# One group of silus, four decay buffers, B's blocks by an AND, and last columns kept in pairs in a Mamba layer kernel

**Profiler page.** The page is one execution under the profiler, slowest core; times in us unless marked ns, Lnnn a source line. Parts: engine busy times, 40 slices in busy tenths (PEclk is TensorE's granted clock), DMA queues, the critical chain, the costliest instruction groups (busy, mean ns, idle before and its releaser), DMA issues.

```text
span 3147.7 us, 61412 instructions; the slowest of 8 cores (3114.0 to 3147.7 us)
## 1 busy us (share of the span) xinstructions
PE 2272.5 (72%) x19847; PEld 1506.1 (48%) x20096; DVE 2451.6 (78%) x1337; ACT 2251.1 (72%) x2626; POOL 1825.7 (58%) x1416
## 2 busy tenths in 40 slices
PE   2667667777577777777657877777766888777768
PEld 2344444544354555555435544555534555455534
DVE  2777777788577888888758887888866888888866
ACT  4677677667477788778757787778846888788832
POOL 0743544444766555666695665665587666556552
PEclk9887887878789888998878998898887888989889
DMA  6578877765778778878858878787776788877774
GB/s 134 97 125 156 136 134 136 132 117 104 162 153 155 145 150 171 175 164 170 180 102 173 172 162 163 167 155 155 152 168 139 167 160 159 156 148 160 156 191 127
DMA packets 1113110, 474.21 MB, mean 151 GB/s; under 512 B 1049248, under 2 KB 1049504, under 8 KB 1112608
## 3 DMA queue, kind: packets, MB, share of 16 engines
q1 hardware_dynamic: 1090304, 394.17, 64.8%
q0 software_dynamic: 22496, 76.10, 10.0%
HBM read 207.74 MB, written 57.44 MB: 84 GB/s over the span
## 4 chain that ended last, share of the span: by engine, by line
ACT 27%; PE 23%; issue 17%; DVE 15%; DMA 11%; POOL 4%; SPq 2%; ACTq 1%; DVEq 0%; POOLq 0%
DVE hb L925 14%; PE pM_t L545 8%; DMA hT_c<-hb 4%; ACT dA_b L798 4%; ACT dA_a L798 4%; ACT dA_c L798 3%; ACT L798 3%; PE pY_t L530 3%; PE pX_b L510 3%; DMA hT_a<-hb 3%; ACT L761 2%; PE pY_t L538 2%; ACT L752 2%; ACT ut L761 2%; DMA xnT<-h_xnT 1%
## 5 line engine op out<-in xcount | busy, mean ns | idle before, releaser
L1035 POOL TENSOR_TENSOR hb<-hb,Cbc 128x1024 bf16<-128x1024 bf16 x256 | 544.5, 2128 | 177.8 <-DVE carry L932 122.0
L925 DVE TENSOR_TENSOR_SCAN hb<-dA_a,carry,pX_b 128x1024 bf16<-128x1024 f32 x128 | 298.7, 2333 | 105.5 <-ACT dA_a L798 60.6
L925 DVE TENSOR_TENSOR_SCAN hb<-dA_c,carry,pX_b 128x1024 bf16<-128x1024 f32 x128 | 298.6, 2333 | 95.9 <-ACT dA_c L798 57.6
L925 DVE TENSOR_TENSOR_SCAN hb<-dA_b,carry,pX_b 128x1024 bf16<-128x1024 f32 x128 | 298.6, 2333 | 87.2 <-ACT dA_b L798 51.8
L545 PE MATMUL pM_t<-xnT,wx 128*128 128x512 bf16 x961 | 309.7, 465 | 52.4 <-DMA xnT<-h_xnT 23.6
L925 DVE TENSOR_TENSOR_SCAN hb<-dA_a,carry,pX_a 128x1024 bf16<-128x1024 f32 x128 | 299.0, 2336 | 41.5 <-PE pX_a L510 15.6
L925 DVE TENSOR_TENSOR_SCAN hb<-dA_c,carry,pX_a 128x1024 bf16<-128x1024 f32 x128 | 298.9, 2335 | 40.0 <-DMA hT_c<-hb 15.2
L925 DVE TENSOR_TENSOR_SCAN hb<-dA_b,carry,pX_a 128x1024 bf16<-128x1024 f32 x128 | 299.1, 2336 | 30.0 <-PE pX_a L510 13.7
L510 PE MATMUL pX_b<-BD,dtuT_a 128*128 128x128 bf16 x2048 | 174.7, 234 | 170.6 <-DVE hb L925 170.6
L510 PE MATMUL pX_b<-BD,dtuT_b 128*128 128x128 bf16 x2048 | 175.1, 235 | 146.6 <-DVE hb L925 146.6
L545 PE MATMUL pM_t<-xnT,wz 128*128 128x512 bf16 x960 | 266.3, 412 | 11.8 <-ACT ff L813 7.3
(11 more groups left out here) (204 smaller groups left out, 6016.2 us busy)
## 6 DMA issues: line engine op xcount, KB each, us to landing
ygt<-h_yg SPq DMA_DIRECT2D x28, 512.0 KB, 4.8
xres<-x POOLq DMA_DIRECT2D x28, 512.0 KB, 7.7
wo_a<-h_WoU SPq DMA_DIRECT2D x25, 512.0 KB, 4.5
wo_b<-h_WoU SPq DMA_DIRECT2D x25, 512.0 KB, 5.5
wo_c<-h_WoU SPq DMA_DIRECT2D x25, 512.0 KB, 4.6
wo_d<-h_WoU SPq DMA_DIRECT2D x25, 512.0 KB, 4.5
wo_e<-h_WoU SPq DMA_DIRECT2D x25, 512.0 KB, 4.6
wo_f<-h_WoU SPq DMA_DIRECT2D x25, 512.0 KB, 4.3
```

The lines of the kernel that those rows point to most:

```text
L925: vector.tensor_tensor_scan(out=hb[:, hb_of(g), :], data0=dA[g % 3][:], data1=pXt[g % 2][:], initial=first, op0=ALU.mult, op1=ALU.add).the ...
L1035: gpsimd.tensor_tensor(out=h, in0=h, in1=Cbc[:, k, :], op=ALU.mult).then_inc(gH, 1)
```

**Starting point.**

| | value |
|---|---|
| median of 3 executions | 3147.52 us (3142.96 to 3199.62) |
| span of the profiled execution, slowest core | 3147.7 us (8 cores: 3114.0 to 3147.7) |
| TensorE busy | 2272.5 us (72%), mean granted clock 0.87 |
| VectorE busy | 2451.6 us (78%) |
| ScalarE busy | 2251.1 us (72%) |
| GpSimd busy | 1825.7 us (58%) |
| a scan, mean | 2.27 to 2.34 us, 1024 of them |
| scans waiting for transposes (`hT`) | 35.9 + 28.7 + 24.9 us |
| a decay exponential of 128x1024 | 1.14 us, 1024 of them |
| windows one to four, stretches 110:720, 780:1450, 1590:2250, 2350:3040 us, VectorE busy | 79%, 80%, 81%, 83% |
| stretch 1530:1590 us, at a turn of windows, VectorE busy | 66% |
| `BD L1007`, `CD L1015` on the chain of waits in 1600:1660 us | 11.1%, 7.3% |

**Computes.**

```python
xn = _layernorm(x, axis=-1)
x = x + attn_ref(xn, ...) + ffn_ref(xn, ...)

# attn_ref (Mamba): d_inner 2048, 16 states, conv over 4 tokens, dt rank 64
proj = einsum('bld,od->blo', x, W_in)
x_s, z, B_s, C_s, dt = split(proj)
x_s = silu(causal_conv(x_s, conv_w) + conv_b)
dt = softplus(einsum('blr,dr->bld', dt, W_dt) + b_dt)
A = -exp(A_log)
    h = exp(dt_t * A) * h + dt_t * b_t * u_t       # scan over tokens, 16 states per channel
    y = einsum('bdn,bn->bd', h, c_t)
y = (ys + u * D) * silu(z)
out = residual + einsum('bld,od->blo', y, W_out)
return layernorm(out) * ln_g + ln_b

# ffn_ref
return einsum('bsk,nk->bsn', x, CB) * (SCB / 127) + bias
```

**Modification.**

- ScalarE: the silu of z, the copy of y and the silu of u now stand in one place (n == 5) in the order z, y, u; the softplus of dt, the statistics and the evacuations are spread over other scans. `u` gets two buffers.
- `dA` and `hT` have four buffers instead of three, and the products with C follow five scans' issue instead of four (LAG 3 becomes 4).
- B's diagonal blocks are made by a bitwise AND of a mask (all ones on the diagonal) with B, each value held twice, on pairs of bf16 as int32. For all windows VectorE makes them, where GpSimd made those of windows two to four.
- The last columns of a batch of four states are kept by two reductions of two columns, each one scan later, instead of one of four columns right behind the fourth scan.
- GpSimd's order within a step is another, the output tile's parts move on TensorE, and the load of `xnT` at the turn is split in two halves and starts earlier.

```diff
...
 NT = 12
-NH = 3
-LAG = 3
+NH = 4
+NE = 4
+LAG = 4
...
-    nc = bass.Bass("TRN2", target_bir_lowering=False)
+    nc = bass.Bass("TRN2", target_bir_lowering=False, dynamic_dma_scratch_size=4096)
...
-        CB = [sb("CB_a", [128, NTB, NT + NS], BF16), sb("CB_b", [128, NTB, NT + NS], BF16)]
+        Ct = [sb("Ct_a", [128, NTB, NT], BF16), sb("Ct_b", [128, NTB, NT], BF16)]
+        Bt = [sb("Bt_a", [128, NTB, NS, 2], BF16), sb("Bt_b", [128, NTB, NS, 2], BF16)]
+        diagm = sb("diagm", [128, 128], mybir.dt.int16)
...
-        ut = sb("ut", [128, T], BF16)
+        ut = [sb("ut_a", [128, T], BF16), sb("ut_b", [128, T], BF16)]
...
-        dA = [sb("dA_" + c, [128, T], F32) for c in "abc"]
+        dA = [sb("dA_" + c, [128, T], F32) for c in "abcd"]
         hb = sb("hb", [128, 5, T], BF16)
-        hT = [sb("hT_" + c, [128, NTB, 128], BF16) for c in "abc"]
+        hT = [sb("hT_" + c, [128, NTB, 128], BF16) for c in "abcd"]
...
@@ -201,7 +205,9 @@
         def carry_of(g):
 
             j, n = g // NS % NJ, g % NS
-            return j * NS + n // 4 * 4 + hb_of(g) - n // 4 % 2
+            if n % 4 >= 2 and hb_of(g // 4 * 4 + 3) == 0:
+                return j * NS + n // 4 * 4 + 5 - n % 4
+            return j * NS + n
...
@@ -427,7 +433,15 @@
                         wz_load(s + 1)
                     if n == 9:
                         wz_keep(s + 1)
-                    if n == 10 and p < NSTEP:
+                    if n == 10 and j == NJ - 2 and s >= 0 and w + 1 < NW:
+
+                        sync.wait_ge(pZ, 2 * s + 4)
+                        sync.wait_ge(qXS[1], 16 * NTB * (w + 1))
+                        for h in range(2):
+                            hs = slice(h * 512, (h + 1) * 512)
+                            ws = slice((w + 1) * T + h * 512, (w + 1) * T + (h + 1) * 512)
+                            sync.dma_start(out=xnT[:, :, hs], in_=h_xnT[:, :, ws]).then_inc(qXW[h], 16)
+                    if n == 11 and p < NSTEP:
                         sync.wait_ge(gDTU, p + 1)
                         if p >= 2:
                             sync.wait_ge(pX, 16 * (p - 1))
@@ -436,11 +450,6 @@
                         wx_load(s + 3)
                     if n == 12 and kind2 == "z":
                         wz_load(s + 2)
...
                 if s % NJ == 0:
-                    if w == 0:
-                        tensor.wait_ge(vBD, n + 1)
-                    else:
-                        tensor.wait_ge(gBD, (w - 1) * NS + n + 1)
+                    tensor.wait_ge(vBD, w * NS + n + 1)
                 if g >= 2:
                     tensor.wait_ge(vS, g - 1)
...
-                            tensor.matmul(pYt[:, hs], ddiag[:, r, :], ut[:, hs], start=(r == 0), stop=False)
+                            tensor.matmul(pYt[:, hs], ddiag[:, r, :], ut[s % 2][:, hs], start=(r == 0), stop=False)
...
@@ -605,11 +611,13 @@
                         project(kind1, p1, 0, range(0, 6))
                     if n == 1 and kind1 is not None:
                         project(kind1, p1, 0, range(6, 8))
+                        if kind1 == "x" and p1 >= NJ:
+                            tensor.wait_ge(qXW[1], 16 * (p1 // NJ))
                         project(kind1, p1, 1, range(0, 4))
                     if n == 2 and kind1 is not None:
                         project(kind1, p1, 1, range(4, 8))
 
-                    if more and n == 4:
+                    if more and n == 3:
                         tensor.wait_ge(gK, p + 1)
                         tensor.wait_ge(aXS, 2 * p + 2)
                         for h in range(2):
@@ -619,7 +627,7 @@
                                 ins = tensor.matmul((M0, M1)[h], kdiag[:, k, :], xs[:, h * 512 + k:h * 512 + k + 512], start=(k == 0), stop=(k == 3))
                             ins.then_inc(pCV, 1)
 
-                    if more and n == 6:
+                    if more and n == 5:
                         tensor.wait_ge(aU, 2 * p + 2)
                         if pj == 0 and pw >= 1:
                             tensor.wait_ge(qDL, 16 * pw)
...
                         yt_wait(tensor, q // 2)
                         tensor.wait_ge(qXL, 16 * (q // 2 + 1))
-                    if q is not None and n == 12:
+                    if q is not None and n == (12 if ff_first(q) else 14):
                         if i is not None:
                             tensor.wait_ge(aSM, i + 1)
                         elif kind2 is not None:
                             evacuated(kind2, p2, 1)
                         else:
                             tensor.wait_ge(aOB, qp + 1)
-                    if q is not None and n in (11, 12, 13, 14):
-                        m0, m1 = {11: (0, 4), 12: (4, 10), 13: (10, 17), 14: (17, 24)}[n] if i is not None else {
-                            11: (0, 6), 12: (6, 12), 13: (12, 18), 14: (18, 24)}[n]
+                    if q is not None and n >= 11:
+                        m0, m1 = 5 * (n - 11), min(5 * (n - 10), 24)
                         half_tile(q, m0, m1)
                     if 0 <= 16 * s + n - LAG and not kept((n - LAG) % NS):
                         do_y(16 * s + n - LAG)
-                    if s >= 0 and n in (8, 13):
-                        do_y_kept(4 * s + (n - 8) // 5)
-                    if s >= 1 and n in (1, 2):
-                        do_y_kept(4 * s - 3 + n)
+                    if s >= 0 and n in (7, 11, 15):
+                        do_y_kept(4 * s + (n - 7) // 4)
+                    if s >= 1 and n == 2:
+                        do_y_kept(4 * s - 1)
+            do_y(NG - 4)
             do_y(NG - 3)
             do_y(NG - 2)
-            do_y_kept(NB - 2)
             do_y_kept(NB - 1)
...
@@ -734,7 +740,8 @@
                 if i >= 1:
                     scalar.wait_ge(qCS, 16 * i)
                 scalar.copy(out=Cev, in_=ps[0:4, 160:288])
-                scalar.copy(out=CB[wb][:, i % NTB, :], in_=ps[:, 128:156]).then_inc(aSM, 1)
+                scalar.copy(out=Ct[wb][:, i % NTB, :], in_=ps[:, 128:140])
+                scalar.copy(out=Bt[wb][:, i % NTB, :, :], in_=ps[:, 140:156].unsqueeze(2).to_broadcast([128, NS, 2])).then_inc(aSM, 1)
 
...
@@ -755,10 +762,10 @@
                 for h in range(2):
                     hs = slice(h * 512, (h + 1) * 512)
                     scalar.wait_ge(pCV, 2 * p + h + 1)
-                    if p >= 1:
-                        scalar.wait_ge(pY, NT * (p - 1) + 1)
-                        scalar.wait_ge(gDTU, p)
-                    scalar.activation(out=ut[:, hs], in_=pM[:, hs], func=AF.Silu,
+                    if p >= 2:
+                        scalar.wait_ge(pY, NT * (p - 2) + 1)
+                        scalar.wait_ge(gDTU, p - 1)
+                    scalar.activation(out=ut[p % 2][:, hs], in_=pM[:, hs], func=AF.Silu,
                                       bias=convb[:, p % NJ:p % NJ + 1]).then_inc(aU, 1)
 
...
@@ -793,26 +800,31 @@
                     if 0 <= g < NG:
                         if n == 0:
                             scalar.wait_ge(gDT, s + 1)
-                        if g >= 3:
-                            scalar.wait_ge(vS, g - 2)
-                        scalar.activation(out=dA[g % 3][:], in_=dt[s % 2][:], func=AF.Exp,
+                        if g >= NE:
+                            scalar.wait_ge(vS, g - NE + 1)
+                        scalar.activation(out=dA[g % NE][:], in_=dt[s % 2][:], func=AF.Exp,
                                           scale=A_neg[:, j * NS + n:j * NS + n + 1]).then_inc(aE, 1)
-                    if n in (0, 1) and qp is not None:
-
-                        feed = ff_first(qp) == (n == 0)
-                        scalar.wait_ge(pOU, 6 * qp + (6 if n == 1 else 2 if feed else 4))
-                        if n == 0 and ln1_step(s - 1) is not None:
+                    if n in (1, 2) and qp is not None:
+
+                        feed = ff_first(qp) == (n == 1)
+                        scalar.wait_ge(pOU, 6 * qp + (6 if n == 2 else 2 if feed else 4))
+                        if n == 1 and ln1_step(s - 1) is not None:
                             scalar.wait_ge(gXN, ln1_step(s - 1) - NTB + 1)
                         if feed:
                             if qp >= 1:
                                 scalar.wait_ge(gFF, qp)
-                            scalar.copy(out=ff[:, 512:1024], in_=(M0, M1)[n]).then_inc((aOA, aOB)[n], 1)
+                            scalar.copy(out=ff[:, 512:1024], in_=(M0, M1)[n - 1]).then_inc((aOA, aOB)[n - 1], 1)
                         else:
                             if qp >= 1:
                                 scalar.wait_ge(gR, qp)
-                            scalar.activation(out=ff[:, 0:512], in_=(M0, M1)[n], func=AF.Identity, scale=st1[:, qp // 2, 2:3],
-                                              bias=st1[:, qp // 2, 1:2]).then_inc((aOA, aOB)[n], 1)
-                    if n == 4 and s >= 1:
```

(190 more changed lines are left out.)

9 lines of the change are left out of this document (5 added, 4 removed).

**Effect.** Run time went down by 11.5%.

| | before | after |
|---|---|---|
| median | 3146.86 us | 2804.19 us |
| ratio | | 0.8846, 95% interval 0.8807 to 0.8886 |
| profiled execution, slowest core | 3147.7 us | 2775.0 us |
| scans' waits for ScalarE's decays | 264.9 us | 31.8 us |
| scans' waits for TensorE's products with B | 175.3 us | 89.8 us |

What follows compares the result with a forecast made beforehand. VectorE's 1024 scans of some 2.33 us were taken to set the order of the whole, the idle time before them being winnable. 130 + 10 + 9 - 29 + 30 + 20 - 45 = 125 us gave 3022 us, range 2925 to 3115.

Steps and rivals of the forecast that it cites:

- ScalarE's term: On ScalarE, one silu group per step and four decay buffers win 130 of the 265 us that scans wait for decays.
- 162 us of table loads saved: On ScalarE, one silu group drops two of four table loads per step: about 63 x 2 x 1.283 = 162 us.
- 60 us of new waiting for the convolution: On ScalarE, u must follow the convolution within the group, so about 1 us per step of waiting returns, 60 us in all.
- a fourth buffer that covers the rest: Decay buffers: the silu group keeps decays away some 8 us; four buffers cover it, as four scans are 9.3 us.
- the long group: Single silu group on ScalarE, met by a late TensorE: scans stall 2 us more per step, with the ANDs about 3230 us.
- TensorE, minus 45 us: On TensorE, 72% busy, a faster pace leaves less room: waits on its products grow by some 45 us.
- the sum of 125 us: Whole kernel: the terms 130 + 10 + 9 - 29 + 30 + 20 - 45 give 125 us won.
- The last columns in pairs: On VectorE, last columns kept two at a time: 384 reductions, about 61 us without waits, 10 us won.
- The turning buffers: Transposes: deeper turning buffers and the later lag save 20 of the 90 us that scans wait for them.
- The AND: On VectorE, about 0.6 us each against 1.219: first sixteen save 9 us, 48 more cost 29 us.
- The turns: Turns of the windows, whose chain runs through GpSimd's builds: GpSimd losing the 48 builds should give 30 us back.

**Why the prediction was wrong, and where it was right.**

**The main cause of the outcome is ScalarE's schedule, the place of the copy of y above all.** Putting its three parts back in the kernel after (three decay buffers, the copy of y ahead of the silu of z, a decay between the silus of z and u) brought the span from 2775.0 to 3046.3 us, 271 of the 373 us that were won. The largest of the three is the place of the copy of y: put back alone it cost 212 us by the ratio and 246 us by the span, and in the kernel before, moving it behind the silu of z and nothing else won 111 us (ratio 0.9648, 0.9606 to 0.9691). So the place of the copy is worth more together with the other parts than without them. The change also moved TensorE's convolution one scan earlier. With ScalarE's three parts put back the convolution waited 165 us for z, and in the kernel before it did not wait for z. So some of the 271 us can be the old order of ScalarE against the new one of TensorE; how much was not measured, as no kernel had both put back. What the place of the copy is worth by itself is the 111 us.

**The step that failed: ScalarE's term, 130 us.** The prediction reckoned with 162 us of table loads saved, 60 us of new waiting for the convolution and a fourth buffer that covers the rest, and took 130 of the 265 us that scans wait for decays. They fell by 233 us, from 264.9 to 31.8. What it left out was ScalarE's largest wait that is not for a free decay buffer: 232.4 us ahead of the copy of y, for the last product of the step before. It mentioned the copy only as a risk in the long group. The change puts the copy behind the silu of z, where it waits 17.2 us and fills the time of the convolution. In the kernel before, that order alone took the waits for decays from 264.9 to 114.0 us. So the 60 us of new waiting came only in part: ahead of the silus of u ScalarE is idle 30.1 us (16.1 and 14.0), and 6 us more ahead of four table loads there.

**The table loads: right in size, their worth not measured by itself.** That two of four loads a step would go was right: the loads at the lines of the decays and of the silus fell from 255 to 135, 154 us less. With one decay put back between the silus the kernel lost 84 us, but ScalarE then also waited 60 to 90 us more for z, depending on the core, so not all of the 84 us belong to the loads. The Trainium skill, "ScalarE: Activation LUTs", section "What ACT_TABLE_LOAD costs", adds to the load of 1283 ns a drain of some 1380 ns for every switch. This case's trace shows the 1283 ns and no drain: the decay ends at 1501.46, the load runs from 1501.47 to 1502.75, and the silu starts at 1502.77. The measurement decides.

**The fourth buffer: needed, but by another path than the one forecast.** The prediction had it cover the time in which the group of silus keeps the decays away. Without it the kernel after lost 94 us, but the scans' waits for decays rose only from 32 to 49 us; those for products with B rose from 90 to 198, as TensorE's convolution waited 121 us for z instead of 11. Alone in the kernel before the buffer gave nothing (0.9993, 0.9936 to 1.005): ScalarE's waits for a free buffer fell by some 250 us and its wait for the last product of y grew by 170.

**The step with the wrong sign: TensorE, minus 45 us.** The prediction had waits on the products with B grow as the pace rose, since TensorE was 72% busy. They fell from 175.3 to 89.8 us. This and ScalarE's term, 103 us more than forecast, are together 234 of the 248 us by which the span fell further than the sum of 125 us. Why they fell is shown only in part. TensorE works in order, and in the kernel after the product with B stands behind a convolution that needs z to be read: with the copy of y put back ahead of z, the convolution waited 224 us for z and the scans 348 us for products, with the same instructions on TensorE. So the convolution's new place leans on ScalarE's new order. In the kernel before the convolution did not wait for z, and moving the copy alone left the waits for products at 194.8 us, so the place of the copy alone does not lower them; what does stays open. TensorE's granted clock rose as well; the stretches of the last window, before and after (us, then busy us of PE, PEld, DVE, ACT, POOL, granted clock, DMA share, GB/s):

```profile
2350.00:3040.00 690.00, 528.75 (x4695) 351.57 (x4758) 573.62 (x253) 526.07 (x561) 440.86 (x325) 0.88 0.77 157
```

```profile
2070.00:2665.00 595.00, 504.04 (x4744) 328.87 (x4742) 570.36 (x254) 481.12 (x528) 413.29 (x307) 0.97 0.93 180
```

TensorE is busy 85% of this stretch after, 77% before, and has a mean granted clock of 0.97 instead of 0.88, of 2.4 GHz: it stayed at the higher of its two levels for longer while its work came closer together. How much of the gain is the clock's was not measured by itself.

**The small terms.** The last columns in pairs were put at 10 us; with one reduction of four back the ratio was 0.886 against 0.8846, nothing that can be measured. The turning buffers were put at 20 us; undone with the lag they cost 15 us, within the intervals. The AND was sized well where it runs alone, 0.68 us against an estimate of 0.6, and badly where it matters: the 64 ANDs took 75.6 us, 48 of them at the turns 65.9 us (75.6 less 9.7 for the first sixteen) and not 29: those that met GpSimd's work took 1.3 to 4.8 us each. The turns became shorter all the same: the nine steps round the three turns took 506 us before and 434 after. With ScalarE's parts put back they took 464; the build of B had left GpSimd, but that this is the reason was not tried alone.

**What stays open.** 101 us remain with ScalarE's parts put back. 42 of them lie at the turns, and most of the rest in the steps of windows one to three. Columns, turning buffers and lag do not carry it in the kernel after. What is left is the order on GpSimd and TensorE, the AND in place of GpSimd's builds, the earlier load of `xnT`, and the rest of ScalarE's order (softplus, statistics, evacuations, two buffers for `u`); no run changed any of these alone.

**What to carry to other kernels.**

Read the waits of the engine that feeds the bottleneck as well as those of the bottleneck: the largest wait of ScalarE that was not for a free buffer, 232 us ahead of one copy, pointed at more than its busy time or its table loads did. In a queue that works in order, an instruction whose input comes late belongs behind those whose input is there; here that alone won 3.5%. A deeper buffer can merely move its producer's wait to the next late input in its queue: alone it gave nothing, with that input moved back it was worth 94 us. And a wait that names a 76% busy engine may begin in the order of a third one's queue.

**What the runs showed of the hardware.**

VectorE's AND of two SBUF inputs and GpSimd's multiplications do not run side by side. At a turn, kernel after, VectorE and GpSimd (start us, us):

```profile
1376.55 0.58 POOL L1144 DMA_DIRECT2D ff<-x  x1 [0.57 <-POOL xres L1134]
...
1377.08 4.42 DVE L921 TENSOR_TENSOR BD<-diagm,Bt_a 128x512 int32<-128x512 int32 x1
1377.15 3.78 POOL L1041 TENSOR_TENSOR CD<-identb,Ct_a 128x1024 bf16<-128x1024 bf16 x2
...
1381.41 2.33 DVE L945 TENSOR_TENSOR_SCAN hb<-dA_d,carry,pX_b 128x1024 bf16<-128x1024 f32 x1
1383.67 0.66 DVE L921 TENSOR_TENSOR BD<-diagm,Bt_a 128x512 int32<-128x512 int32 x1
```

Of the 48 ANDs at the turns, 27 took 0.66 to 0.68 us and 21 took 1.31 to 4.76. With GpSimd idle the AND takes 0.66 us; beside two of GpSimd's builds it takes 4.42 us, about its own time and GpSimd's 3.78 us together, and the next scan waits behind it. The scan, with one input in SBUF and one in PSUM, keeps 2.32 to 2.35 us beside GpSimd's products. This agrees with the Trainium skill, "SBUF — State Buffer", section "Who interferes with whom": a VectorE instruction with two SBUF inputs contends with a GpSimd instruction that reads SBUF, and the shared pair of ports is an exclusive lock. The section also says that the order of issue decides who blocks. The AND is recorded as started 0.07 us ahead of the first build and still waited for both, but GpSimd was then still issuing a DMA (1376.55 to 1377.13), so these rows do not decide that point.
